# Reordering the end of the attention part, the router and the token counts, and taking the eight score products of a group in one piece

**Trace summary.** The page is one execution under the profiler, slowest core; times in us unless marked ns, Lnnn a source line. Parts: engine busy times, 40 slices in busy tenths (PEclk is TensorE's granted clock), DMA queues, the critical chain, the costliest instruction groups (busy, mean ns, idle before and its releaser), DMA issues.

```text
span 283.4 us, 5191 instructions
## 1 busy us (share of the span) xinstructions
PE 266.9 (94%) x1622; PEld 238.7 (84%) x1622; DVE 192.5 (68%) x562; ACT 141.4 (50%) x321; POOL 120.8 (43%) x136
## 2 busy tenths in 40 slices
PE   1679999999999997999999999899999999999996
PEld 1658888998898896667998988799999999998875
DVE  1899897687467697758437322166888888886286
ACT  3519948838828834426313102135766766764210
POOL 0340664445444680100477777300555555556300
PEclk9999999999999999999999999999999999999999
DMA  4519994005006006000024222332334334212396
GB/s 135 187 24 311 257 191 131 0 10 160 1 2 167 0 2 250 1 3 0 28 82 127 73 71 86 92 87 65 95 101 122 116 100 127 71 59 69 112 348 251
DMA packets 20798, 29.16 MB, mean 103 GB/s; under 512 B 3031, under 2 KB 15402, under 8 KB 20774
## 3 DMA queue, kind: packets, MB, share of 16 engines
q1 hardware_dynamic: 17256, 21.76, 27.1%
q0 software_dynamic: 3408, 7.02, 7.2%
q10 hardware_dynamic: 110, 0.08, 0.1%
HBM read 16.38 MB, written 12.46 MB: 102 GB/s over the span
## 4 chain that ended last, share of the span: by engine, by line
PE 62%; DVE 12%; POOL 9%; issue 8%; DMA 5%; ACT 2%; POOLq 1%; SPq 0%; DVEq 0%; ACTq 0%
PE bank L1380 12%; POOL sorted_x L473 8%; PE bank L1180 7%; PE bank L1187 6%; PE bank L1155 4%; PE bank L1259 4%; PE bank L1139 4%; PE bank L1197 4%; PE bank L1401 3%; PE bank L1153 2%; PE bank L1399 2%; PE bank L1242 2%; PE bank L1371 2%; PE bank L1387 2%; PE bank L1373 2%
## 5 line engine op out<-in xcount | busy, mean ns | idle before, releaser
L1242 PE MATMUL bank<-x3t,wgu 128*128 128x512 f32 x240 | 58.8, 399 | 0.0
L482 POOL DMA_INDIRECT routed<-ys,dest x39 | 37.9, 972 | 47.1 <-DVE ys L1052 39.2
L1242 PEld LDWEIGHTS bank<-x3t,wgu 128*128 128x128 f32 x240 | 44.6, 188 | 10.3
L473 POOL DMA_INDIRECT sorted_x<-x,pos x32 | 32.6, 1017 | 29.6 <-DVE pos L965 20.2
L598 ACT ACTIVATE sg<-bank 128x512 f32<-128x512 f32 x24 | 14.3, 597 | 50.3 <-PE bank L1242 50.2
L783 DVE TENSOR_TENSOR hid<-bank,sg 128x512 f32<-128x512 f32 x24 | 16.6, 690 | 28.8 <-ACT sg L598 20.9
L1259 PE MATMUL bank<-wsdn,hid 128*128 128x192 f32 x192 | 32.4, 326 | 0.6 <-DVE hid L783 0.6
L1259 PEld LDWEIGHTS bank<-wsdn,hid 128*128 128x128 f32 x192 | 31.4, 190 | 1.3 <-issue 1.0
L409 POOL TENSOR_TENSOR rstd<-var_eps,half_neg 128x4 f32<-128x4 f32 x12 | 12.8, 1066 | 41.4 <-DVE var_eps L689 41.3
L422 POOL TENSOR_TENSOR wgu<-stage,wgu 128x768 fp32r<-128x768 f32 x12 | 22.0, 1854 | 10.0 <-DVE xt L718 9.8
L1380 PE MATMUL bank<-wgu,xst_even 128*128 x105 | 21.6, 347 | 0.0
(11 more groups left out here) (158 smaller groups left out, 551.2 us busy)
## 6 DMA issues: line engine op xcount, KB each, us to landing
stage<-w_gu_dram SPq DMA_DIRECT2D x12, 384.0 KB, 3.4
sorted_x<-zero SPq DMA_DIRECT2D x1, 3783.0 KB, 21.8
xs<-sorted_x SPq DMA_DIRECT2D x39, 97.0 KB, 1.9
wgu<-routed SPq DMA_DIRECT2D x8, 384.0 KB, 6.3
stage<-w_dn_dram SPq DMA_DIRECT2D x4, 384.0 KB, 4.7
out_dram<-h SPq DMA_DIRECT2D x3, 384.0 KB, 4.9
ids<-windows_dram SPq DMA_DIRECT2D x4, 198.0 KB
routed<-ys,dest POOLq DMA_INDIRECT x39
```

Of the source, the lines that this page charges most:

```text
L473: pool.indirect_dma_start(out=sorted_x, out_offset=bass.IndirectOffsetOnAxis(ap=pos[:, k, t:t + 1].bitcast(U32), axis=0), in_=x3[:, t, :], ...
L482: pool.indirect_dma_start(out=routed, out_offset=bass.IndirectOffsetOnAxis(ap=dest[:, odd, j:j + 1].bitcast(U32), axis=0), in_=ys[:, odd, ...
L1242: mm = pe.matmul(bank[2 + 2 * (m % 2) + k][:, :], w, x, start=n == 0, stop=n == 4)
```

**Old kernel.**

| | us |
|---|---|
| time, median of 3 runs | 285.23 |
| profiled execution, its own time | 285.31 |
| its span | 283.4 |
| TensorE busy, of the span | 266.9 (94%) |
| VectorE busy | 192.5 (68%) |
| ScalarE busy | 141.4 (50%) |
| GpSimd busy | 120.8 (43%) |
| granted TensorE clock, mean | 1.0 of full speed |
| weighted products of the last group begin | 99.0 |
| choice of experts begins | 125.35 |
| first routed rows transposed | 184.38 |

**Reference program.**

```python
# tokens: 8 x 256, D = 192; h [tokens, 192] float32
h = layernorm(conv_embed(ids)) * gamma + beta             # windows of 7 one-hot tokens
n = layernorm(h)
q, k = elu(n @ Wq) + 1, elu(n @ Wk) + 1                   # 4 heads of 64
v = n @ Wv
out = causal_sum(q . k * v) / max(causal_sum(q . k), 1e-6)
h = h + (out @ Wo) * sigmoid(n @ Wg)
x = layernorm(h)
probs = softmax(x @ router_w)                             # 8 experts
gates, idx = top_k(probs, 2); gates /= sum(gates)
routed = sum over the two of gates * (silu(x @ w_gate[e]) * (x @ w_up[e])) @ w_down[e]
shared = (silu(x @ ws_gate) * (x @ ws_up)) @ ws_down      # hidden 768
alpha = sigmoid(x @ sg_w + sg_b)
h = h + alpha * shared + (1 - alpha) * routed
```

**Change tried.** Eight things change together. (1) All eight score products of a group stand together; the output projection of the group ahead follows them, and ScalarE converts the expert weights behind all eight evictions. (2) The last group is handled in halves of two tiles: its transposes of the attention result, its outputs, statistics, norm and router. (3) The router multiplies by high and low weights side by side (64 output rows), three products in place of five, and a reduction adds both parts. (4) Counts run in float32r, ordered by expert; two scans of VectorE take the place of chains of shifted additions. (5) The shared expert's first products use a third pair of banks, and hid is made later. (6) Silu's table is loaded by a small operation before its first use. (7) Constants are made one group earlier. (8) In the tail the routed results are added one at a time.

```diff
+        def pair_of(g, m):
+            return (0, 1, 2, 0, 1, 0)[m] if g == 0 else m % 2
+        def output_bank(g, b):
+            return bank[(7, 3)[b]] if g == GROUPS - 1 else bank[2 + b]
...
 # GpSimd, attention(g)
                 if not more:
+                    low_chunk(g, 1)
                     rsqrt(2, g - 1)
-                    low_chunk(g, 1)
                     low_chunk(g, 2)
...
 # ScalarE
                     act.activation(sT[:, n, :], score_bank(n)[:, 0:384], ACT.Copy).then_inc(s_ev, 1)
-                    if n == 3:
-                        for j in range(LANES):
-                            high_chunk(g, j)
+                for j in range(LANES):
+                    high_chunk(g, j)
                 if more:
                     high(g + 1)
                 else:
                     high3(0)
+                    turned_last(0)
                     high3(1)
...
             logits(0)
-            turned(GROUPS - 1)
+            turned_last(1)
             high3(2)
             logits(1)
+            act.activation(spent[:, :], half_gb[:, :], ACT.Silu)
+            high3_last(0)
             logits(2)
-            shared(0, 0, 1)
-            high3(GROUPS - 1)
-            logits(GROUPS - 1)
-            shared(0, 1, 3)
+            high3_last(1)
+            logits(GROUPS - 1, 0)
+            logits(GROUPS - 1, 1)
+            shared(0, 0, 3)
...
 # VectorE
             low3(0)
             normed3(2)
             divide(GROUPS - 1, 1)
             low3(1)
+            for b in range(2):
+                gated(GROUPS - 1, (2 * b, 2 * b + 1))
+                residual(GROUPS - 1, (2 * b, 2 * b + 1))
+                statistics3_last(b)
             low3(2)
-            for half in ((0, 1), (2, 3)):
-                gated(GROUPS - 1, half)
-                residual(GROUPS - 1, half)
-            statistics(2, GROUPS - 1, lambda t: tile_of(h, GROUPS - 1, t)[:, 0, :], 1e-5, s_res)
+            normed3_last(0)
+            normed3_last(1)
             logits(0)
-            dve.memset(run[:, :, :, :], 0.0).then_inc(s_clear, 1)
             dve.memset(ends[:, :, :], 0.0).then_inc(s_clear, 1)
             dve.memset(expert[:, :], 0).then_inc(s_clear, 1)
-            normed3(GROUPS - 1)
+            low3_last(0)
             logits(1)
-            shared_hidden(0, 0)
-            low3(GROUPS - 1)
+            low3_last(1)
             logits(2)
             logits(GROUPS - 1)
...
-            step(dve.tensor_copy(run[:, 0, EXPERTS:, :], bank[1][:, 0:P].rearrange("p (t e) -> p t e", t=TILES)))
-            for n, d in enumerate((1, 2, 4, 8)):
-                a, b = n % 2, 1 - n % 2
-                step(dve.tensor_tensor(run[:, b, EXPERTS:, :], run[:, a, EXPERTS:, :],
-                                       run[:, a, EXPERTS - d:EXPERTS - d + TILES, :], ALU.add))
+            step(dve.tensor_tensor_scan(run[:, :, :].rearrange("p e t -> p (e t)"),
+                                        fresh[:, :, :].rearrange("p e t -> p (e t)"), bank[1][:, 0:P], 0.0,
+                                        ALU.mult, ALU.add))
...
             for m in range(HTILES):
                 shared_hidden(3, m)
                 if m == 0:
                     results(ROUNDS - 1, 0)
                 if m >= HTILES - 3:
-                    add_routed(m - HTILES + 3)
-            add_routed(GROUPS - 1)
+                    add_routed((m - HTILES + 3) // 2, (m - HTILES + 3) % 2)
+            for n in range(3, 2 * GROUPS):
+                add_routed(n // 2, n % 2)
...
 # TensorE
+            def turns_last(b):
+                pe.wait_ge(s_nrm, 4 * (GROUPS - 1) + 2 * b + 2)
+                if b == 0:
+                    pe.wait_ge(s_ev, 8 * GROUPS)
+                for pair in range(2):
+                    for t in (2 * b, 2 * b + 1):
+                        mm = pe.transpose(bank[4 + pair][:, t * P:(t + 1) * P],
+                                          weighed[:, t, 2 * pair:2 * pair + 2, :].rearrange("p h c -> p (h c)"),
+                                          ident[:, :])
+                    mm.then_inc(s_oTp, 1)
...
             def router(g, b=None):
-                for k, (x, w) in enumerate(pieces(x3t, wr, slice(0, ROUTER), slice(g * GN, (g + 1) * GN))):
-                    mm = pe.matmul(bank[6][0:ROUTER, :], w, x, start=k == 0, stop=k == 4)
+                for k, (a, w) in enumerate(((0, 0), (1, 0), (2, 2))):
+                    mm = pe.matmul(router_bank(b)[0:2 * ROUTER, cols], wr[:, w:w + 2, :].rearrange("p a r -> p (a r)"),
+                                   x3t[:, a, o + cols.start:o + cols.stop], start=k == 0, stop=k == 2)
                 mm.then_inc(s_lgT, 1)
...
                 values_gates(g)
-                scores(g, 0)
-                scores(g, 2)
+                for n in range(0, 8, 2):
+                    scores(g, n)
                 if g:
-                    output(g - 1, False)
-                scores(g, 4)
-                scores(g, 6)
+                    output(g - 1)
                 for n in range(4):
                     weighted(g, n)
...
                 for n in range(4, 8):
                     weighted(g, n)
+                    if n == 4 and not more:
+                        turns_last(0)
                 if not more:
                     transposes3(1)
+                    output_last(0)
...
-            pe.wait_ge(s_nrm, GT * GROUPS - 2)
+            turns_last(1)
             router(0)
-            turns(GROUPS - 1)
+            output_last(1)
             transposes3(2)
-            output(GROUPS - 1, True)
-            logits(0)
             router(1)
             pe.wait_ge(s_glo, CHUNKS)
+            shared_up(0, 0, (0,))
+            logits(0)
+            transposes3_last(0)
+            router(2)
+            transposes3_last(1)
+            logits(1)
             pe.wait_ge(s_wog, TILES)
-            shared_up(0, 0, (0,))
-            router(2)
             shared_up(0, 0, (1,))
-            logits(1)
-            transposes3(GROUPS - 1)
             logits(2)
-            shared_up(0, 1, (0,))
-            router(GROUPS - 1)
-            shared_up(0, 1, (1,))
-            logits(GROUPS - 1)
+            router(GROUPS - 1, 0)
+            router(GROUPS - 1, 1)
+            logits(GROUPS - 1, 0)
+            logits(GROUPS - 1, 1)
+            shared_up(0, 1)
+            pe.wait_ge(s_lgc, GROUPS + 1)
+            pe.wait_ge(s_lgv, GROUPS)
             shared_up(0, 2)
             counts(0)
```

More of the change, by code:

```diff
@@ L94, in tower @@
         spare = count[:, P + 2 * TILES + EXPERTS + SLOTS:]
-        ones = sb("ones", [P, P])
+        ones = sb("ones", [P, P], F32R)
+        behind = sb("behind", [P, P], F32R)
+        fresh = sb("fresh", [P, EXPERTS, TILES])
         raw_r = sb("raw_r", [P, 2, ROUTER])
@@ L100, in tower @@
         first_no = sb("first_no", [P, 1])
+        spent = sb("spent", [P, 1])
         lg = sb("lg", [P, TILES, EXPERTS + 1])
@@ L155, in tower @@
         ratio = sb("ratio", [P, TILES])
-        pick = sb("pick", [P, 2, TILES, EXPERTS])
+        pick = sb("pick", [P, 2, TILES, EXPERTS], F32R)
         best = sb("best", [P, 2, TILES, 1])
@@ L162, in tower @@
         alpha = sb("alpha", [P, 2, TILES])
-        run = sb("run", [P, 2, EXPERTS + TILES, EXPERTS])
+        run = sb("run", [P, EXPERTS, TILES])
         wide = sb("wide", [P, EXPERTS, TILES])
@@ L251, in tower @@
         s_cnt = sem("s_cnt")
+        s_ones = sem("s_ones")
         s_pos = sem("s_pos")
@@ L314, in conv_bank, with up_bank, shared_bank, router_bank @@
             return bank[t // 2 + (2 if g == 1 else 0)]
+        def pair_of(g, m):
+            return (0, 1, 2, 0, 1, 0)[m] if g == 0 else m % 2
+        def up_bank(g, m):
+            return bank[3 + 2 * pair_of(g, m)]
+        def output_bank(g, b):
+            return bank[(7, 3)[b]] if g == GROUPS - 1 else bank[2 + b]
+        def shared_bank(g, m):
+            return bank[2 + 2 * pair_of(g, m)]
         def gate_of(g, t):
             return gt[:, bass.ds(g % 2, 1), t, :]
+        def router_bank(b):
+            return bank[0 if b else 6]
         def tile_of(x, g, t):
@@ L409, in rsqrt, with rsqrt_last @@
                 pool.tensor_tensor(out, var, half_neg[:, :], ALU.pow).then_inc(s_rs[k], 1)
+            def rsqrt_last(b):
+                pool.wait_ge(s_ve[2], GROUPS + b)
+                at = slice(TILES - GT + 2 * b, TILES - GT + 2 * b + 2)
+                pool.tensor_tensor(rstd3[:, at], var_eps3[:, at], half_neg[:, 0:2], ALU.pow).then_inc(s_rs[2], 1)
             def affine(g, n):
@@ L451, in _ @@
             pool.memset(vp[:, :, :, HD:HD + 1], 1.0).then_inc(s_const, 1)
-            pool.memset(ones[:, :], 1.0).then_inc(s_const, 1)
+            pool.memset(fresh[:, :, 1:], 1.0).then_inc(s_const, 1)
+            pool.memset(fresh[:, :, 0:1], 0.0).then_inc(s_const, 1)
             pool.wait_ge(s_whi, 2)
@@ L459, in _ @@
                 attention(g)
-            rsqrt(2, GROUPS - 1)
+            rsqrt_last(0)
```

(180 more changed lines are left out.)

17 lines of the change are left out of this document (5 added, 12 removed).

**Predicted.** TensorE was taken to bound the kernel, busy 266.9 of 283.4 us. Removed products and waits against new waits, with -0.4 us for small waits, summed to -1.1 us: 284.1 us, range 282.0 to 286.2.

**After the run.** The kernel now needs 0.8% more time.

The changed kernel takes 288.28 us (median of 19 runs, 285.26 to 291.66); the kernel before takes 285.45 us beside it. The ratio is 1.008, with a 95% interval of 1.0059 to 1.0102: slower by 0.8%. The two slowest executions, 290.02 and 291.66 us, are more than 1.5% above the fastest and stand outside the ratio; the median of the other 17 is 287.79 us.

What follows compares the result with a forecast made beforehand.

Steps and rivals of the forecast that it cites:

- 0.6 us gained in the tail: Tail: the routed rows are added singly, so TensorE's 0.6 us wait for hid should go, -0.6 us.
- Token positions 3 to 4 us earlier: Positions, ready at 136.69 us before, come 3 to 4 us earlier through the two scans and a shorter last group.
- The 0.9 us wait for the sorted rows gone: Earlier positions reach TensorE only through its 0.9 us wait for the sorted rows, counted as -0.9 us.
- Three new eviction waits, +0.9 us: Three more groups have eight score products together; TensorE waits 0.3 us in each for ScalarE's evictions, +0.9 us.
- A wait of 1.1 us for the divide inside the weighted products: Last group: transposes between the weighted products wait for VectorE's divide, as outputs come about 1.8 us later; +1.1 us.
- 2.5 us of new waits before the last group's transposes: Last group: with four outputs gone ahead, less work fills the statistics, so about 2.5 us of new waits.
- the router's products and the old wait: Router: three products per group in place of five, -1.9 us; old waits at 108 to 110 us, -1.5 us.
- The strongest other side: Last group: VectorE's whole chain delayed by 1.8 us, TensorE without filler waits per link, 286.3 us; slower overall had chance 0.23.

**Why the prediction was wrong.**

The main cause of the slowdown is the new order of the score products: all eight in one piece, with the outputs of the group ahead and the conversion of the expert weights behind them. Put back alone, with everything else of the change kept, the kernel takes 283.55 us, 0.6% faster than before; put alone into the old kernel, it makes that 288.55 us, 1.4% slower by the ratio. The forecast was 284.1 us (282.0 to 286.2), faster; measured were 288.28 us, slower.

- **Every wait was priced by its length, and the sum had no term for a loss of clock.** This is the step that failed most. At a clock of 0.999 or more the changed kernel took 285.26 and 285.28 us, inside the range; the median is 3.0 us above that. Nine of 19 executions had 0.988 or less and took 288.8 us or more. With the old score order all eight executions had 0.998 or more; on the same chip seven of 14 executions of two variants that keep the new order had 0.988. So the order brings this loss too. Through which wait it does so stays open. With the last group's first transposes moved behind its last weighted product, which takes away a wait of 1.6 us, none of ten executions fell to 0.988 and the median is 285.13 us; but that was on another chip, and no execution at 0.988 was profiled.
- **0.6 us gained in the tail** failed too. TensorE's wait for hid (the shared expert's hidden values) went there, as said. But six additions of 5.87 us in all now stand behind VectorE's last hid product and hold up the last sums: the span ends 3.75 us after TensorE's last product, in place of 2.75. Rounds and tail together took 98.9 us after 99.0. Two other profiled kernels with the old tail took 98.7 us there, four with the new one 98.6 to 99.1. The reason was argued from the traces, with no run of its own.
- **Token positions 3 to 4 us earlier** failed. Only the old score order gives 3.0 us. With the scores in one piece and an undisturbed start (GpSimd's conversion of the values' weights held back at the start), positions came at 136.36 us, 0.3 us earlier than before: the late outputs delay the last group's whole chain by nearly what the scans and halves save. The order was priced only on TensorE's own path, and on VectorE's up to the divide, and not on the chain of VectorE that leads on to the positions. In the old kernel the order alone moved them from 136.69 to 139.76 us.
- **The 0.9 us wait for the sorted rows gone** came nearly true all the same: 0.2 us is left, as TensorE itself comes to the rows later. So the late positions cost little time here.
- **Three new eviction waits, +0.9 us** was right. There are three more, of 0.36 us or a little above: 1.1 us.
- **A wait of 1.1 us for the divide inside the weighted products** was right in kind and small in size: 1.6 us. VectorE gets its gating input 2.1 us later than before, after 3.84 us of idleness, and has no slack before the divide. With the old order 0.5 us is left of it. These 1.1 us and the 1.1 us of eviction waits are what the order costs TensorE at full clock.
- **2.5 us of new waits before the last group's transposes** was about right: 1.22 us for ScalarE's copy and 1.37 us for the norm. They come from the halves and not from the order, as they stay with the old order (1.2 and 1.3 us).
- **That the router's products and the old wait would give back time** was right: three products take 0.69 us in place of 1.16 for five, and the last transposes of the attention result no longer wait. With the old score order, the rest of the change brings 1.8 us (285.35 to 283.55), and token positions at 133.68 in place of 136.69 us.

The Trainium skill, "TensorE: Matmul & The Clock Gate", section "What's actually happening", says that the clock gate has two levels, set by how busy the array has lately been, and that the same kernel can meet it differently from run to run. By that rule the trace agrees: where it fell, the granted clock was 0.50, and the same kernel had between 0.982 and 1.0 as its mean.

The strongest other side that the prediction named was that VectorE's chain of the last group is delayed in full and TensorE waits for each link, 286.3 us. Part of it is what happened: the chain came 2.1 us later, but the order lengthened TensorE's wait at one link only, the divide, and at full clock the time was 285.3 us. It lacked the loss of clock.

**What to carry to other kernels.**

When a producer's output is moved behind other work of the same engine, price the move on the consumer's chain as well. In the old kernel the order alone brought 1.0 us of eviction waits by the last group's values and 2.1 us more for VectorE, and all 3.1 us arrived at the token positions, because that chain had no slack. New waits of TensorE can come with a loss of clock that costs more than their length; look at the granted clock of several executions, not of the profiled one alone. When a change bundles several parts, run each suspected part alone in both directions: here seven parts gained 1.8 us and one gave back 4.7.

**What the hardware showed beyond that.**

- The clock can be halved behind a pause (0.50 of full speed from 20 to 22 us). With 7 in place of 11 warming products (of zeros, ahead of the first transposes) the old kernel paused 3.5 us in the profiled execution, and nine of ten executions had a mean clock of 0.994 or less. Pauses of 2.0 and 2.4 us at the same place passed with the clock whole in the profiled executions of two other kernels, while one of 2.06 us did not. So the length of the pause does not settle it.
- VectorE's h (four operations, each reading two tiles of SBUF) took 3.22 us while GpSimd's subtraction of 2.15 us ran, and 1.40 us when that started 0.13 us behind it. The Trainium skill, "SBUF — State Buffer", section "SBUF: two separate sides", says that the two engines share a pair of ports as an exclusive lock, and that an operation of VectorE with two inputs in SBUF is blocked by one of GpSimd that reads SBUF until it ends. By that rule the trace agrees: h grew by 1.8 us. It was seen in the old kernel too (3.22 us beside 2.29). There GpSimd began at 11.81 us in place of 13.08, so which executions meet it depends on when the weights arrive.
